# Adding the turned convolution result to x on VectorE, straight from PSUM

**Profile.** How to read it: one execution, slowest core, us unless ns; L and a number is a source line. 1 busy time by engine, 2 the same in 40 slices (tenths; PEclk the granted TensorE clock), 3 DMA queues, 4 the chain that set the end, 5 groups by cost and what they waited for, 6 DMA issues and landing times.

```text
span 687.8 us, 12848 instructions
## 1 busy us (share of the span) xinstructions
PE 676.6 (98%) x4814; PEld 367.7 (53%) x4826; DVE 577.8 (84%) x1038; ACT 414.2 (60%) x646; POOL 292.2 (42%) x423
## 2 busy tenths in 40 slices
PE   9999999999899999999999999999999999999997
PEld 6666777655444444676654444444444444444445
DVE  5999999898898997659957889988898888898891
ACT  4789899875689898667667444433444433434440
POOL 6899999997855463547301430111110011110000
PEclk9999999999999999999999999999999999999999
DMA  8698775353579889996141353253332234352244
GB/s 298 193 321 226 214 233 155 110 185 63 144 169 190 168 197 193 240 368 245 30 124 16 63 118 73 70 93 92 78 91 40 69 92 92 77 80 59 62 69 114
DMA packets 155389, 94.85 MB, mean 138 GB/s; under 512 B 133824, under 2 KB 134336, under 8 KB 155328
## 3 DMA queue, kind: packets, MB, share of 16 engines
q1 hardware_dynamic: 153600, 90.02, 52.3%
q0 software_dynamic: 1200, 3.93, 1.6%
q10 hardware_dynamic: 528, 0.09, 0.1%
HBM read 53.04 MB, written 8.47 MB: 89 GB/s over the span
## 4 chain that ended last, share of the span: by engine, by line
PE 68%; POOL 16%; DVE 8%; DMA 3%; issue 2%; ACT 1%; SPq 1%; POOLq 0%; ACTq 0%
PE psum L959 29%; PE psum L991 15%; PE psum L886 8%; POOL phase_space L586 7%; PE psum L898 4%; PE psum L942 4%; PE psum L920 4%; POOL phase_space L604 2%; POOL phase_space L607 2%; POOL x_sb L612 2%; PE psum L744 1%; POOL phase_space L589 1%; DMA phase_space<-in_taps 1%; DVE phase_space L1342 1%; PE psum L975 1%
## 5 line engine op out<-in xcount | busy, mean ns | idle before, releaser
L959 PE MATMUL psum<-phase_space 128*128 128x512 f16 x1024 | 223.8, 380 | 0.1
L959 PEld LDWEIGHTS psum<-phase_space 128*128 128x128 f16 x1024 | 100.0, 98 | 122.3 <-issue 1.7
L744 PE MATMUL psum<-phase_space 64*64 64x288 f32 x2304 | 149.3, 405 | 1.2 <-DVE phase_space L1351 0.6
L744 PEld LDWEIGHTS psum<-phase_space 64*64 64x64 f32 x2304 | 99.7, 133 | 44.9 <-issue 4.1
L716 POOL DMA_DIRECT2D out<-x_sb x15 | 9.3, 621 | 234.7 <-DVE x_sb L1524 234.7
L991 PE MATMUL psum<-phase_space 128*128 128x512 f16 x480 | 105.7, 380 | 0.0
L1289 ACT ACTIVATE phase_space<-psum,b_scalars 128x512 f32<-128x512 f32 x64 | 43.4, 681 | 75.3 <-PE psum L959 75.1
L1295 ACT ACTIVATE phase_space<-phase_space,magic 128x1024 f32<-128x1024 f32 x32 | 36.4, 1148 | 77.3 <-DVE phase_space L1508 77.3
L886 PE MATMUL psum<-phase_space 128*128 128x512 bf16 (+1 forms) x377 | 78.0, 362 | 2.8 <-DMA phase_space<-phase_space 1.6
L991 PEld LDWEIGHTS psum<-phase_space 128*128 128x128 f16 x480 | 47.0, 98 | 56.6
L1493 DVE SCALAR_TENSOR_TENSOR phase_space<-psum,b_scalars,phase_space 128x512 f32<-128x512 f32 x64 | 47.7, 748 | 28.5 <-ACT phase_space L1289 28.4
(11 more groups left out here) (123 smaller groups left out, 1063.0 us busy)
## 6 DMA issues: line engine op xcount, KB each, us to landing
phase_space<-in_L_weights SPq DMA_DIRECT2D x24, 512.0 KB, 5.8
phase_space<-in_L_weights SPq DMA_DIRECT2D x12, 704.0 KB, 5.8
phase_space<-kpad SPq DMA_DIRECT2D x14, 512.0 KB, 5.1
phase_space<-in_context_heads SPq DMA_DIRECT2D x15, 384.0 KB, 6.4
x_sb<-in_x_tiles SPq DMA_DIRECT2D x16, 256.0 KB, 6.1
phase_space<-in_context_turned SPq DMA_DIRECT2D x8, 512.0 KB, 6.2
x_between<-x_sb SPq DMA_DIRECT2D x16, 256.0 KB
x_sb<-x_between SPq DMA_DIRECT2D x16, 256.0 KB, 7.1
```

The costliest lines, as they stand in the source:

```text
L744: return nc.tensor.matmul(at(dst, 0, [[64, B], [1, NP]]), toep[n % 2][row:row + Q, hh, shift:shift + Q], kv[n % 2][row:row + Q, IN_SLOT[j] ...
L959: last = nc.tensor.matmul(bank(2 * (m % 3) + w), fb_qT[n % 2][:, kk % 2, kk // 2, :], b_wT[w][:, kk // 2, c * 512:(c + 1) * 512], start=(k ...
```

**Timings so far.**

| | before |
|---|---|
| time, median of 3 runs | 689.89 us (689.44 to 689.92) |
| profiled execution, its own time | 689.63 us |
| its span in the profile | 687.8 us |
| PE busy | 676.6 us (98%) |
| DVE busy | 577.8 us (84%) |
| ACT busy | 414.2 us (60%) |
| POOL busy | 292.2 us (42%) |
| granted TensorE clock | 1.0 throughout |

**Reference program.**

```python
def _L0_xattn_ref(k, v, q, ssm_kernel, D, head_dim):   # k = v = context, q = layernorm(x)
    ...
    kv = jnp.einsum('bhil,bhjl->bijhl', k_, v_)
    kv_f = jnp.fft.rfft(kv, n=fft_size)
    kernel_f = jnp.fft.rfft(ssm_kernel, n=fft_size)
    y = jnp.fft.irfft(kv_f * kernel_f, n=fft_size)[..., :L]
    out = y + kv * D[None, None, None, :, None]
    out = jnp.einsum('bijhl,bhil->bjhl', out, q_)
    ...
x = x + jnp.tanh(g_xattn[0]) * _L0_xattn_ref(ctx_2048, ctx_2048, _layernorm(x, axis=-1), L0_xattn_ssm_kernel, L0_xattn_D, 8)
```

**Change tried.** VectorE does, for results 0 to 13, one `scalar_tensor_tensor` that reads bank 4 and x, multiplies by the gate and adds, ahead of its products of step n. The semaphore of the finished addition, `s_r0`, also tells TensorE that bank 4 has been read. Results 14 and 15 go through ScalarE's copy and GpSimd's addition as before.

```diff
                 def add_result(n):
-                    pool.wait_ge(s_re, n + 1)
+                    pool.wait_ge(s_re, n + 3 - NT)
...
                         conv_offset(n + 3)
-                    if n >= 2:
-                        add_result(n - 2)
...
                     if n >= 2 and hh == 1:
-                        pe.wait_ge(s_re, n - 1)
+                        pe.wait_ge(s_r0, n - 1)
...
                     else:
-                        pe.wait_ge(s_re, NT - 1 + t)
+                        pe.wait_ge(s_re, t + 1)
...
                 def copy_result(n, bk):
                     act.wait_ge(s_rt, n + 1)
-                    if n >= 2:
-                        act.wait_ge(s_r0, n - 1)
...
-                    if n >= 2:
-                        copy_result(n - 2, 4)
...
+                def add_turned(n):
+                    dve.wait_ge(s_rt, n + 1)
+                    if n == 0:
+                        dve.wait_ge(s_tanh, 1)
+                    nc.vector.scalar_tensor_tensor(x_sb[:, n, :], bank(4), gates[:, 0:1], x_sb[:, n, :],
+                                                   ALU.mult, ALU.add).then_inc(s_r0, 1)
...
                         a_weight_mean(TOT_STEP[n])
+                    if n >= 2:
+                        add_turned(n - 2)
                     products(n, 0)
```

**Estimate beforehand.** The prediction took VectorE to bound the early steady convolution tiles and TensorE everything behind the stage. Terms of +1.9, +0.3 and +0.4 us summed to +2.6 us; it forecast 692.5 us, 8 times in 10 between 688.8 and 696.5.

**Effect.** New time over old: 1.0072, so slower.

| | before | after |
|---|---|---|
| time, median of 4 runs each | 689.66 us (689.42 to 689.92) | 694.49 us (694.12 to 694.64) |
| ratio | | 1.0072, 95% interval 1.0059 to 1.0085 |
| span of the profiled execution | 687.8 us | 692.8 us |
| DVE busy | 577.8 us | 589.1 us |
| POOL busy | 292.2 us | 274.2 us |

The kernel became 4.8 us slower, although GpSimd and ScalarE lost work. The chain that ended last has changed hands: GpSimd had 16% of it before and has 1% now, VectorE had 8% and has 23%. The line of before stands first, that of after second.

The account below looks back on a forecast made before the run.

Parts of the forecast that it names:

- the 2.6 us that were added up: Convolution stage: about 1.9 us from steady tiles, perhaps 0.3 in the opening and 0.4 at the end, passing to the kernel's end.
- the new addition costs VectorE about 0.75 us per step: Convolution, VectorE: the new operation has the form of a product that took 0.75 us, so it adds that per tile.
- the overload fades: Steady convolution tiles: VectorE 0.44 us over GpSimd's 9.86 early, under TensorE's 9.79 late; about +1.9 us in all.
- TensorE needs 9.79 us per step: Convolution: two halves of 4.60 us and the turning of 0.59 us put TensorE just behind GpSimd's 9.86 us per tile.
- GpSimd's relief: Steady convolution: taking the 1.28 us addition from GpSimd gains at most 0.07 us per tile, under 1 us over about eleven.
- the opening: Start of the convolution stage: VectorE also waits for the turning ahead of its products, perhaps +0.3 us.
- the end: End of the convolution stage: VectorE's last products come after one more addition, perhaps +0.4 us.
- The way to the other side: Convolution: the fold loosens from GpSimd, VectorE drops under TensorE's 9.79 us, time about 688.3 us; faster by over 0.2%: chance 0.15.

**Why the prediction was right, and where its steps missed.**

The prediction named 692.5 us, between 688.8 and 696.5, with VectorE as the new bound of the convolution stage. The kernel took 694.49 us against 689.66 us. VectorE did become the bound, but the loss of 4.8 us is nearly twice the 2.6 us that were added up; the time fell into the range because the range was wide. The main cause is that VectorE's step of the convolution takes 10.23 us where GpSimd's took 9.86 us. Two parts of these 10.23 us make the difference, and taking either away is enough to make the kernel faster than before: the new addition (0.74 us; with it cut to one column the kernel took 687.31 us), and the time for which the fold, VectorE's addition of one half of its products to the other, stands behind a GpSimd instruction (0.77 us more than with GpSimd's pairs of context rows started 0.30 us later, a kernel that took 687.88 us). With the addition cut, the loss of the steady steps was gone, and almost all of the gain over before came in the steps from 11 on.

- That the new addition costs VectorE about 0.75 us per step: right. It took 0.74 us in the steady steps.
- That the overload fades, with 10.3 us per step early and 9.5 us late, below TensorE's need: this is the step that failed. VectorE's busy time of before was taken as its need, and it was lower in the late stretch because the fold happened to be short there: 1.22 us at 109.69 us, against 2.14 us one step earlier. With GpSimd following VectorE the fold was 2.06 to 2.10 us in every step from 0 to 11, and the steady step stayed at 10.23 us. From step 2 to step 11 the kernel lost 3.5 us against GpSimd's pace of before, and its folds fell 4.62 us behind those of before, where about 1.9 us had been forecast for the steady steps. GpSimd's phase is a result of the change itself: relieved of its addition, GpSimd stopped setting the pace and now waits up to 1.8 us per step for VectorE's statistics, so its pairs start at a fixed time ahead of the fold. GpSimd's own pace was no plain need either: its three pair operations took about 4.1 us in each steady step before, in which they stood behind the fold for some 1 us, and 3.11 us after.
- That TensorE needs 9.79 us per step, so that GpSimd's relief could bring at most 0.07 us: wrong. It was added up from separate halves of 4.60 us. With VectorE relieved of both costs, 144 matmuls took 8.89 us in one go and the turning 0.59 us, 9.48 us per step. That kernel, which leaves out most of the addition, took 685.33 us; the kernel with GpSimd's pairs 0.30 us later does the whole addition and has a step of 9.46 us. The room under GpSimd's 9.86 us was about 0.4 us per step, not 0.07.
- That the opening costs some 0.3 us and the end 0.4 us more: the two sizes were near, a lag of 0.46 us at step 2, and 0.45 us more from the fold of step 14 (4.06 us) to TensorE's first matmul of the next stage (4.51 us). What the sum left out lies between them: from step 11 to step 14 about 1 us of the lag came back, in steps where GpSimd also had the next stage's norm to do and had been the bound before.
- The way to the other side was named rightly, a fold no longer stretched by GpSimd, at 688.3 us. The change alone does not take it; two idle GpSimd operations per step do, with 687.88 us.

The Trainium skill bears on this in "SBUF — State Buffer": by its section "Who interferes with whom" a VectorE instruction with two SBUF inputs contends with a GpSimd instruction that reads SBUF, and by its section "SBUF: two separate sides" whichever of the two starts first has the shared pair of ports for the whole instruction, and the other is blocked, not slowed. The traces agree: the fold has both inputs in SBUF and takes 1.2 us at its shortest and, in the kernels before and after, up to 2.14 us behind a pair operation, while VectorE's first product, which reads one input from PSUM, kept its 1.20 to 1.23 us in every step. By the section "Who interferes with whom" of that page of the Trainium skill a VectorE instruction with at most one SBUF input, outside the two-port performance modes, does not contend with GpSimd, and the trace agrees: the new addition, with PSUM as its other input, took 0.73 to 0.75 us in all 14 steps that have it.

**What to carry to other kernels.**

Moving work off the engine that set the pace made it a follower here, and its instructions then came at a fixed phase of the new leader. Look for an instruction on VectorE that reads two tiles in SBUF while GpSimd reads SBUF too, and compare its shortest and longest record: a spread such as the 1.2 to 2.1 us of the fold is a sign that one stands behind the other, and that the busy time read from the profile is not the need. A shift of the engine with slack by a fraction of an instruction, or cutting its instruction into pieces, can decide who pays; here either turned a loss of 0.7% into a gain of 0.2 to 0.3%. The shift has to be the right one: by 0.30 us it gave 687.88 us, by 0.9 us 694.21 us.

**What the runs showed of the hardware.**

- The wait of VectorE and GpSimd for each other shows neither as idle time in the timeline nor as a wait; it is inside the record of the instruction that stands, and the chain of waits has it as "issue" (0.74 us in the steady step). Over all runs the fold was 1.19 us at its shortest and 2.20 us at its longest, and GpSimd's short pair operation of 128x256 was 0.73 us in most steps before and 1.72 us in most steps after.
- The cost went to the one that came second. With the pairs 0.30 us later, the three pair operations took 4.10 us in place of 3.11, and the fold 1.29 us in place of 2.06.
- On TensorE two halves of 72 matmuls of 64x64 by 288 columns took 4.60 us each when something stood between them, and 8.89 us together when nothing did and VectorE did not hold them up, at a granted clock of 1.0, the higher of its two levels (2.4 GHz), throughout.
